# Scale and shift of two layer normalisations in one ScalarE pass, with the shift computed on POOL

**Profiler page.** The page is one execution under the profiler, slowest core; times in us unless marked ns, Lnnn a source line. Parts: engine busy times, 40 slices in busy tenths (PEclk is TensorE's granted clock), DMA queues, the critical chain, the costliest instruction groups (busy, mean ns, idle before and its releaser), DMA issues. The chain is left out here.

```text
span 579.8 us, 10540 instructions
## 1 busy us (share of the span) xinstructions
PE 523.0 (90%) x3292; PEld 407.8 (70%) x3292; DVE 423.2 (73%) x740; ACT 350.7 (60%) x523; POOL 187.5 (32%) x193
## 2 busy tenths in 40 slices
PE   4789999999999999864089999999999999999993
PEld 3344555554555554531079999999999999999993
DVE  4846788788878878794377887778877787777861
ACT  1646657465756544421267777787777877777760
POOL 6940232526252615243202223222322223222221
PEclk9999999999999999996579999999999999999998
DMA  6741030211220102021497656776677756676300
GB/s 178 229 124 46 0 92 1 84 46 51 77 82 0 47 27 73 2 73 37 141 339 249 217 185 211 241 244 206 198 205 247 242 191 203 214 237 233 112 17 0
DMA packets 57412, 78.28 MB, mean 135 GB/s; under 512 B 9274, under 2 KB 48187, under 8 KB 57392
## 3 DMA queue, kind: packets, MB, share of 16 engines
q1 hardware_dynamic: 53040, 66.44, 36.3%
q0 software_dynamic: 4352, 11.60, 5.7%
HBM read 66.43 MB, written 12.69 MB: 136 GB/s over the span
## 5 line engine op out<-in xcount | busy, mean ns | idle before, releaser
L1191 POOL DMA_INDIRECT out<-o,o_idx x46 | 68.1, 1480 | 226.1 <-DVE o L1285 132.4
L1346 PE MATMUL O<-w_h,h_h 128*128 128x256 f32 x368 | 106.1, 288 | 0.3 <-DVE h_l L1270 0.2
L1346 PE MATMUL O<-w_h,h_l 128*128 128x256 f32 x368 | 104.1, 283 | 0.0
L1346 PE MATMUL O<-w_l,h_h 128*128 128x256 f32 x368 | 104.0, 283 | 0.0
L1270 DVE TENSOR_TENSOR h_l<-h_f,h_h 128x512 fp32r<-128x512 f32 x92 | 61.7, 689 | 20.9 <-ACT h_h L1230 18.8
L1346 PEld LDWEIGHTS O<-w_h,h_h 128*128 128x128 f32 x368 | 70.1, 191 | 0.8 <-DVE h_l L1270 0.4
L1346 PEld LDWEIGHTS O<-w_l,h_h 128*128 128x128 f32 x368 | 70.2, 191 | 0.0
L1346 PEld LDWEIGHTS O<-w_h,h_l 128*128 128x128 f32 x368 | 70.2, 191 | 0.0
L1257 DVE TENSOR_TENSOR w_l<-w_raw,w_h 128x2048 fp32r<-128x2048 f32 x23 | 52.7, 2293 | 17.1 <-ACT w_h L1216 17.1
L1005 PE MATMUL O<-p_f,vbd 128*128 128x512 f32 x128 | 62.3, 600 | 1.5 <-issue 1.5
L1230 ACT CAST h_h<-h_f 128x512 fp32r<-128x512 f32 x92 | 57.2, 621 | 4.1
(11 more groups left out here) (166 smaller groups left out, 1149.9 us busy)
## 6 DMA issues: line engine op xcount, KB each, us to landing
w_raw<-W SPq DMA_DIRECT2D x46, 1024.0 KB, 6.9
g<-bins SPq DMA_DIRECT2D x23, 260.0 KB, 2.7
xt<-x SPq DMA_DIRECT2D x8, 512.0 KB, 4.9
pay<-x SPq DMA_DIRECT2D x8, 512.0 KB, 3.6
bins<-padding POOLq DMA_DIRECT2D x2, 1170.0 KB, 7.9
mi<-mask SPq DMA_DIRECT2D x8, 128.0 KB, 4.5
miT<-maskT SPq DMA_DIRECT2D x8, 128.0 KB, 2.9
out<-o,o_idx POOLq DMA_INDIRECT x46, 3.6
```

What stands on the lines that cost most here:

```text
L1191: pool.indirect_dma_start(out=out_rows, out_offset=bass.IndirectOffsetOnAxis(ap=o_idx[b.h][:, t:t + 1], axis=0), in_=o_sb[b.h][:, t, :], i ...
L1346: mm = pe.matmul(O[t][:, 0:H], hh[b.h][:, f, z], ww[b.h][:, f, :], start=(f == 0 and n == 0), stop=(f == FC - 1 and n == 2))
```

**Timings so far.**

| | before |
|---|---|
| median of three runs | 585.52 us (582.54 to 586.07) |
| the profiled execution's own time | 581.6 us |
| its span | 579.8 us |
| mean granted TensorE clock | 0.966 of full speed |
| busy share of PE, DVE, ACT, POOL | 90%, 73%, 60%, 32% |
| attention stage, up to the first expert matmul | about 292.7 us of the span |
| PE busy from 150 to 178 us, one step of the middle | 27.5 of 28.0 us |
| DVE, ACT, POOL busy in it | 23.1, 16.4, 11.4 us |
| PE busy from 264 to 300 us, end of the attention stage | 14.6 of 36.0 us |

**Reference program.**

```python
def _layernorm(x, axis=-1, eps=1e-05):
    m = jnp.mean(x, axis=axis, keepdims=True)
    v = jnp.var(x, axis=axis, keepdims=True)
    return (x - m) / jnp.sqrt(v + eps)

# x: (4, 1024, 256), ctx_1024: (4, 64, 256), 16 heads of 16, mask of ones
x = x + tanh(g_xattn) * xattn(_layernorm(x), ctx_1024, ctx_1024, mask, Wq, bq, Wk, bk, Wv, bv, Wo, bo)
x = x + tanh(g_ffn)  * ffn(_layernorm(x), Wr, br, W1, W2)
# ffn: route = sigmoid(x @ Wr + br); each token takes the expert of its largest route value,
#      y = gelu(x @ W1[e]) @ W2[e], times that value
```

**Change tried.** The normalisation (x - m) * r is written as x * r + (-m * r), with r the reciprocal deviation. For the first one, ScalarE made two passes over each tile (add -m, then multiply by r) and now makes one. The second one was a VectorE operation per tile and is now a ScalarE pass per tile, placed between two groups of exponentials and the copies of the turned tiles. POOL computes -m also for the second, and -m * r for both. VectorE keeps the copy of the mean into the row that is scattered. The waits follow.

```diff
@@ -185,6 +185,9 @@
         ve = sb("ve", [P, T], f32, A)
         rs = sb("rs", [P, T], f32, A)
         nm = sb("nm", [P, T], f32, A)
+        nmr = sb("nmr", [P, T], f32, A)
+        nm2 = sb("nm2", [P, T], f32, A)
+        nmr2 = sb("nmr2", [P, T], f32, A)
         xn = sb("xn", [P, T, H], f32, A)
         xnT = sb("xnT", [P, HC, BLK], f32, A)
         q_h = [sb(f"q_h{i}", [P, HC, BLK], f32r, A) for i in range(2)]
@@ -237,7 +240,7 @@
         s = {n: sem(n) for n in (
             "keys_in", "wq_in", "wv_in", "wo_in", "router_in", "keys_twice", "kbd_ready", "x_in0", "x_in1", "m_in0", "m_in1",
             "pool_const", "setup_dve", "setup_act", "setup_pe",
-            "tmask_ready", "kmask_ready", "xb_done", "rstd_ready", "x_centred", "negated", "rstd2_ready", "k_ready", "v_ready",
+            "tmask_ready", "kmask_ready", "xb_done", "rstd_ready", "negated", "shift_ready", "negated2", "shift2_ready", "rstd2_ready", "k_ready", "v_ready",
             "stat_ready", "xn_ready", "xT_done", "xnT_ready", "q_done", "rows_in0", "rows_in1", "den_ready", "ezT_done", "ez_used", "q_hi", "q_ready",
             "tok_scored", "max_done", "mxT_done", "mx_ready",
             "tsc_done", "exp_done", "pv_done", "ctx_done", "wo_done",
@@ -419,12 +422,18 @@
                     wait(pool, steps, b.k + 1, s["pool_passed"])
                     pool.tensor_tensor(result, eps_out[:], half_exp[:], ALU.pow).then_inc(done_, 1)
 
+                def shift(b, minus_mean, scale, result, negated, scaled, done_):
+                    wait(pool, negated, b.k + 1, s["pool_passed"])
+                    wait(pool, scaled, b.k + 1, s["pool_passed"])
+                    pool.tensor_tensor(result[:], minus_mean[:], scale, ALU.mult).then_inc(done_, 1)
+
                 def norm1_scales(n):
                     wait(pool, s["stat_ready"], T * (n.k + 1), s["pool_passed"])
-                    wait(pool, s["x_centred"], T * n.k, s["pool_passed"])
+                    wait(pool, s["shift_ready"], n.k, s["pool_passed"])
                     pool.tensor_scalar(nm[:], mv[:, :, 0], -1.0, None, ALU.mult).then_inc(s["negated"], 1)
                     wait(pool, s["xn_ready"], T * n.k, s["pool_passed"])
                     rstd(n, mv, ve, rs[:], s["stat_ready"], s["rstd_ready"], s["eps1"])
+                    shift(n, nm, rs[:], nmr, s["negated"], s["rstd_ready"], s["shift_ready"])
                     if isinstance(n.k, int) and n.k == 0:
                         other_keys()
                         padding_tiles()
@@ -451,7 +460,12 @@
                             in_=pay[b.h][:, t, :], in_offset=None).then_inc(scat[b.h], 16)
 
                 def norm2_scale(c):
+                    wait(pool, s["stat2_ready"], T * (c.k + 1), s["pool_passed"])
+                    wait(pool, s["shift2_ready"], c.k, s["pool_passed"])
+                    pool.tensor_scalar(nm2[:], mv2[:, :, 0], -1.0, None, ALU.mult).then_inc(s["negated2"], 1)
                     rstd(c, mv2, ve2, pay[c.h][:, :, C_RSTD], s["stat2_ready"], s["rstd2_ready"], s["eps2"])
+                    wait(pool, s["xn2_ready"], T * c.k, s["pool_passed"])
+                    shift(c, nm2, pay[c.h][:, :, C_RSTD], nmr2, s["negated2"], s["rstd2_ready"], s["shift2_ready"])
 
                 def other_keys():
 
@@ -500,16 +514,19 @@
 
                 def norm1(n):
 
-                    act.wait_ge(s["negated"], n.k + 1)
+                    act.wait_ge(s["shift_ready"], n.k + 1)
                     wait(act, s["xT_done"], HC * n.k)
                     for t in range(T):
-                        act.activation(xn[:, t, :], xt[n.h][:, t, :], ACT.Identity, bias=nm[:, t:t + 1])\
-                           .then_inc(s["x_centred"], 1)
-                    act.wait_ge(s["rstd_ready"], n.k + 1)
+                        act.activation(xn[:, t, :], xt[n.h][:, t, :], ACT.Identity, bias=nmr[:, t:t + 1],
+                                       scale=rs[:, t:t + 1]).then_inc(s["xn_ready"], 1)
+
+                def norm2(c):
+
+                    act.wait_ge(s["shift2_ready"], c.k + 1)
+                    wait(act, s["x2T_done"], HC * c.k)
                     for t in range(T):
-                        act.wait_ge(s["x_centred"], T * n.k + t + 1)
-                        act.activation(xn[:, t, :], xn[:, t, :], ACT.Copy, scale=rs[:, t:t + 1])\
-                           .then_inc(s["xn_ready"], 1)
+                        act.activation(xn2[:, t, :], pay[c.h][:, t, 0:H], ACT.Identity, bias=nmr2[:, t:t + 1],
+                                       scale=pay[c.h][:, t, C_RSTD:C_RSTD + 1]).then_inc(s["xn2_ready"], 1)
 
                 def xn_copy(a, c):
                     act.wait_ge(s["xT_done"], HC * a.k + c + 1)
@@ -590,6 +607,7 @@
                         sums(b, 1)
                         exps(b, 3)
                     if c is not None:
+                        norm2(c)
                         xn2_copy(c)
                     if b is not None:
                         sums(b, 2)
@@ -677,7 +695,7 @@
 
                 def x_ready(n):
                     dve.wait_ge(x_in[n.h], 16 * (n.m + 1))
-                    wait(dve, s["x_centred"], T * n.k, s["dve_passed"])
+                    wait(dve, s["negated"], n.k, s["dve_passed"])
                     lnc.begin(n.k)
 
                 def x_stats(n, t):
@@ -729,13 +747,8 @@
                     dve.wait_ge(s["x1_done"], 2 * (c.k + 1))
                     norm_stats(c, pay[c.h], st2, mv2, s["stat2_ready"], ln2c)
 
-                def norm2(c):
-                    dve.wait_ge(s["rstd2_ready"], c.k + 1)
-                    wait(dve, s["x2T_done"], HC * c.k)
-                    for t in range(T):
-                        dve.tensor_scalar(xn2[:, t, :], pay[c.h][:, t, 0:H], mv2[:, t, 0:1],
-                                          pay[c.h][:, t, C_RSTD:C_RSTD + 1], ALU.subtract, ALU.mult)\
-                           .then_inc(s["xn2_ready"], 1)
+                def mean2(c):
+                    dve.wait_ge(s["stat2_ready"], T * (c.k + 1))
                     dve.tensor_copy(pay[c.h][:, :, C_MEAN], mv2[:, :, 0]).then_inc(s["pay_ready"], 1)
 
                 rch = Chain(dve, s["chain_route"], 7)
@@ -830,7 +843,7 @@
                         residual(c)
                         norm2_stats(c)
                         slots_and_q_lo(d, None)
-                        norm2(c)
+                        mean2(c)
                         return
                     if n is not None or d is not None:
                         first(n, d)
```

**Estimate beforehand.** PE was taken to bound the attention stage. Terms of 1.5 (middle blocks), 1.2 and 0.7 us (drain) summed to +3.4 us on 585.5; the stated forecast was 588.0 us, range 584.0 to 592.5.

**Outcome.** Run time went up by 0.7%.

| | before | after |
|---|---|---|
| median (20 runs each) | 585.08 us (581.33 to 588.12) | 589.35 us (585.01 to 594.23) |
| ratio after to before, 95% interval | | 1.007 (1.0047 to 1.0092) |
| the profiled execution's own time, its span | 581.6, 579.8 us | 586.94, 585.2 us |
| VectorE, ScalarE, POOL busy over the span | 423.2, 350.7, 187.5 us | 410.0, 357.3, 192.3 us |
| maxima copy of block 3 to that of block 8, five blocks | 145.14 us | 146.72 us |

What follows compares the result with a forecast made beforehand.

Steps and rivals of the forecast that it cites:

- The first normalisation is worth about nothing: Attention stage, first normalisation: ScalarE's 1.7 us freed per block turns into waiting for PE; gain about nothing.
- A middle block loses 0.3 to 0.5 us at PE's turn of the tiles: Second normalisation, middle blocks: PE loses 0.3 to 0.5 us, has back about 0.2; +1.5 us over six blocks.
- ScalarE's four tiles take 1.7 us: Second normalisation: ScalarE's four tiles take 1.7 us against 2.1, so the last tile comes some 0.6 us later.
- The drain of the pipeline costs 1.9 us: Drain, where nothing hides the chain: the last block loses 1.2 us and the one before it 0.7.
- The rival: Late tiles delay copies, logits, maxima by 1 us in eight blocks: 593.5 us; slower by over 1%, chance 0.15.
- the expert stage is unchanged: Expert stage, behind the attention stage: the change was claimed to leave its time unchanged.

**Why the prediction was right in its direction and its range, and which terms were off.**

The kernel went from 585.08 to 589.35 us, ratio 1.007 (1.0047 to 1.0092); 588.0 us, within 584.0 to 592.5, and a change within 1% had been forecast. The cause, shown by experiments: the second normalisation's chain, from VectorE's statistics over POOL to the four normalised tiles, had been hidden behind PE's value products with nothing to spare in a middle block, and not hidden in the drain, the last steps of the stage, in which no new block enters. The change made it longer: by 0.87 us in a middle block, all of it from POOL's two additional operations, and by 1.3 us in each of the last two blocks, 0.68 from POOL and 0.62 from ScalarE's slower tiles. With the second part of the change alone the kernel took 591.63 us against 584.40 (ratio 1.0109); with the first part alone 583.13 against 584.40 (0.9971). With POOL's two operations kept and the pass given back to VectorE it took 589.98 (1.0076); with the pass on ScalarE and POOL's two operations taken away (the mean is then not subtracted) 586.48 (1.0034). With two more small operations in POOL's chain, 0.85 us, the middle blocks grew by another 0.82 us each, to 30.22, and the kernel took 595.02 us against 582.75 (1.0195).

The number itself was in part luck. The forecast's terms add up to +3.4 us, which on 585.5 gives 588.9 and not the 588.0 that was stated; two of its terms were too small; and the first part, put at nothing, may have given back a microsecond or two.

Point by point:

- The first normalisation is worth about nothing, because ScalarE's saved time lies ahead of a wait for PE. The wait is as described: middle blocks follow each other at 29.05 us with and without this part, and the idle time ahead of ScalarE's copy of the denominators (`den`) grew from 1.11 to 2.33 us. The saving had been put at 1.7 us and is 1.2, since the remaining pass is slower. Whether this part gains something elsewhere stays open. Two comparisons say so, 0.9971 (0.9946 to 0.9996) with this part alone, and 1.0109 without it against 1.0070 with it; no stretch of a trace shows it.
- A middle block loses 0.3 to 0.5 us at PE's turn of the tiles and has 0.2 back through earlier maxima, 1.5 us over six blocks. Right in mechanism, somewhat small in size: 0.49 us lost and 0.12 back in the step looked at, 29.40 us per block against 29.05, so 0.35 where the forecast's 1.5 over six makes 0.25. Over the five middle blocks it was 1.58 us, over six 1.76. The last tile is later by 0.87 us, where 0.6 had been put, and the first by 0.93, where about 1 had been put.
- ScalarE's four tiles take 1.7 us. This term was too small. They take 2.07 us, in the first normalisation as well: one pass takes 590 to 593 ns where the pass with a bias column alone took 502 and the one with a scale column alone 496. The price was read from a pass with one operand column, and the new one has two. The Trainium skill states this price, page "ScalarE: Activation LUTs", section "What ACT_TABLE_LOAD costs": a pass with a bias pointer costs about 280 ns and 0.833 ns per element, and each such pointer operand accounts for about 93 ns. For 256 elements that makes an estimated 493 ns with one pointer and 586 with two; the trace agrees, with 502 and 590.
- The drain of the pipeline costs 1.9 us, 1.2 in the last block and 0.7 in the one before it. This is the step that was mis-sized most: it costs 3.37 us. The chain is longer by 1.3 us in both blocks, so the block before the last pays nearly twice the 0.7 put for it: 0.69 us on the way to its rstd (POOL's reciprocal deviation), of which 0.32 is POOL's negation and 0.37 a VectorE operation held up, and 0.98 from there to its router's exponential. The last one loses 1.41 us from rstd to exponential, of which 0.37 is POOL's shift, 0.6 ScalarE's slower tiles (2.08 us against VectorE's 1.46) and 0.4 the logits at a lower granted clock.
- The rival, that late tiles cost each of eight blocks a full microsecond (593.5 us): not so in the middle, where it is 0.35 us per block; in the last two blocks it is more than a microsecond each.
- That the expert stage is unchanged: right, 299.9 us from the expert table to the end in both traces.

What the sum had not seen is a second-order wait, worth 0.37 us: with its two operations ahead, POOL scatters half a microsecond later, the rows of the next block are loaded later, and POOL adds the bias to them at a time when VectorE wants its routing operation `eq`. That one ended with POOL's operation in both traces, after 1.53 us before and 1.90 us after, where it takes 0.17 us in a middle block. The Trainium skill, page "SBUF — State Buffer", section "SBUF: two separate sides", tells of a pair of SBUF ports that VectorE and GpSimd take as an exclusive lock, held for a whole instruction, when VectorE has two inputs in SBUF and the GpSimd operation reads SBUF; `eq` has two, POOL's addition reads its rows there, and the trace agrees in that `eq` ended within 0.05 us of it.

VectorE's busy time fell by 13.2 us (423.2 to 410.0) and this bought only the 0.12 us per block named above: VectorE was not on PE's path otherwise, while the arrival of the tiles was.

**What to carry to other kernels.**

Where the engine that bounds a stage takes over a result without any wait, look at how many tenths of a microsecond the chain behind it has to spare, and count what the change adds to its latency, not what it takes off a busy engine: here 13 us less of VectorE bought almost nothing, and 0.9 to 1.3 us more of latency per block, part of it hidden in the middle, cost 4.3 us. Two tiny operations on POOL, one ahead of the reciprocal deviation and one behind, are 0.3 to 0.5 us each with their semaphores; in the drain of this pipeline, where nothing hides the chain, all of it was paid. Price a fused pass by its own operands, not by the pass that it replaces.

**What the runs showed of the hardware.**

- A ScalarE pass over 128x256 in fp32 with scale and bias from columns takes 590 to 593 ns, with either alone 496 or 502. Four in a row take 2.07 against 1.70 us, so the second column is paid back to back too.
- A VectorE operation of 32 elements per partition with two inputs that met POOL's addition of 1024 elements per partition in the drain took 1.53 to 2.38 us in the seven traces, where it takes 0.17 to 0.19 us otherwise, and ended within 0.06 us of it.
- At the end of the attention stage, with PE idle most of the time, the granted clock was 0.50 of full speed (the lower level, 1.2 GHz) during the turn of the last block's tiles in both kernels. During the logits it was 0.60 before and 0.50 after, and the same four matmuls took 3.15 and 3.58 us; in the kernel with ScalarE's pass and no shift it was 0.67 and 2.82 us. PE had stood idle for 4.95, 5.83 and 5.14 us ahead of the turn in the three. Some tenths of a microsecond between single traces come from this alone.

The windows of the last logits, before and then after; columns: stretch, its length, busy time and count on PE, PEld, VectorE, ScalarE and POOL, granted clock, DMA share, GB/s.

```profile
267.80:271.00 3.20, 3.13 (x4) 0.36 (x4) 0.00 (x0) 0.03 (x1) 1.34 (x2) 0.60 0.24 86
```

After:

```profile
272.60:276.20 3.60, 3.57 (x4) 0.36 (x4) 0.00 (x0) 0.00 (x0) 0.99 (x2) 0.50 0.20 74
```

The four matmuls (x4) are busy for nearly the whole window in both; what differs is the granted clock. The small matmul behind them (four of 8 columns) took 0.41 us before, at a granted clock of 1.00, and 0.59 after, at 0.50.
